# Channel sums of a graph layer's rows and squares: two PSUM accumulators over the pass instead of strided sums per group

### Which function is being tuned?

```python
msg = x[src] * edge_weight[:, None]
agg = segment_sum(msg, dst, 50000)
out = agg @ W_rel.T + b_rel + x @ W_root.T
mean, var = out.mean(axis=0), out.var(axis=0)      # per channel, over the nodes
out = (out - mean) * rsqrt(var + EPS) * gamma + beta
out = relu(relu(out) + x)
x = layernorm(x + out)                             # per node
```

### What was edited?

The sums are kept in two PSUM banks of 128 x 512. For each pair of rows VectorE adds `res` to `sum_ps` and the squares to `sq_ps`; after the last group the banks are copied to SBUF, TensorE sums them over the partitions with a ones column, and the two halves of each are added. The `part` buffers, the zero column, the strided reductions and the matmuls per group are gone. The fill of `g_in` is issued by ScalarE, at the head of its step, in place of VectorE.

```diff
@@ -1422,11 +1422,13 @@
             two_ident, bend_by = sb1("two_ident", [P, P]), sb1("bend_by", [P, 1])
             twice, rsq, var2, std2, rstd2 = (sb("twice", [P, G, C]), sb("rsq", [P, G]), sb("var2", [P, G]),
                                              sb("std2", [P, G]), sb("rstd2", [P, G]))
-        part, one_col, zero_col = sb("part", [P, 2, C], slots=2), sb1("one_col", [P, 1]), sb1("zero_col", [P, 1])
+        if not norm:
+            one_col, totals, first = sb1("one_col", [P, 1]), sb("totals", [P, 2 * C], slots=2), sb1("first", [1, 2, C])
         turn_ps = [ctx.enter_context(nc.psum_tensor(f"{name}_turn{n}", [P, 2, C], F32)) for n in range(PAIRS)]
         y_ps = [ctx.enter_context(nc.psum_tensor(f"{name}_y{n}", [P, 2, C], F32)) for n in range(PAIRS)]
         both_ps = [turn_ps, y_ps]
-        stat_ps = ctx.enter_context(nc.psum_tensor(f"{name}_stat", [P, 2 * C], F32))
+        if not norm:
+            sum_ps, sq_ps = (ctx.enter_context(nc.psum_tensor(f"{name}_{n}", [P, 2 * C], F32)) for n in ("sum", "sq"))
         T = lambda n, per=1, lead=0: Tally(nc, f"{name}_{n}", per, lead)
         loaded = [T(f"loaded{u}", 32) for u in range(SL)]
         gathered = [T(f"gathered{u}", 16 * G) for u in range(SL)]
@@ -1446,9 +1448,9 @@
         inverted = T("inverted", 2)
         kept = T("kept", 1)
         squared = T("squared", 1)
-        reduced = T("reduced", 2, lead=SL)
-        totalled = T("totalled", 1, lead=SL)
-        total = T("total", 1)
+        row_summed = T("row_summed", PAIRS, lead=SL)
+        sq_summed = T("sq_summed", PAIRS, lead=SL)
+        gathered_up, crossed, first_out = T("gathered_up"), T("crossed"), T("first_out")
         stored = [T(f"stored{u}", 16) for u in range(SL)]
         s_set = nc.alloc_semaphore(f"{name}_set")
         beat = nc.alloc_semaphore(f"{name}_beat")
@@ -1471,8 +1473,7 @@
 
             engine.wait_ge(*rows_used(g - SL))
             src = default[0:parts].unsqueeze(1).to_broadcast([parts, tiles, C])
-            copy = engine.copy if hyper else engine.tensor_copy
-            copy(g_in[u][0:parts, 0:tiles, :], src).then_inc(filled.sem, 1)
+            engine.copy(g_in[u][0:parts, 0:tiles, :], src).then_inc(filled.sem, 1)
 
         with nc.Block() as block:
             @block.sync
@@ -1509,10 +1510,7 @@
             def _(pe):
                 turned.open(pe)
                 mapped.open(pe)
-                totalled.open(pe)
                 pe.wait_ge(s_set, 1)
-                if not norm:
-                    pe.matmul(stat_ps[0:1, :], zero_col[:], part[0][:].rearrange("p s f -> p (s f)"), start=True, stop=False)
 
                 def turn_group(g, u, turn, parts, tiles):
                     pe.wait_ge(loaded[u].sem, loaded[u].at(turn))
@@ -1533,11 +1531,6 @@
                                 ins = pe.matmul(y_ps[n][0:parts, j % 2, :], x_T[u % 2][:, n, j % 2, h * P:h * P + parts],
                                                 matrix[:, h, :], start=(h == 0), stop=(h == H - 1))
                         ins.then_inc(mapped.sem, 1)
-
-                def total_group(g, u, turn, parts, tiles):
-                    pe.wait_ge(reduced.sem, reduced.at(g))
-                    pe.matmul(stat_ps[0:1, :], one_col[0:parts, :], part[u % 2][0:parts].rearrange("p s f -> p (s f)"),
-                              start=False, stop=False).then_inc(totalled.sem, 1)
 
                 def double_group(g, u, turn, parts, tiles):
                     pe.wait_ge(ready.sem, ready.at(g - 2))
@@ -1556,10 +1549,12 @@
                     if norm:
                         pipeline(pe, SL, (1, turn_group), (0, map_group))
                     else:
-                        pipeline(pe, SL, (1, turn_group), (0, map_group), (-1, total_group))
+                        pipeline(pe, SL, (1, turn_group), (0, map_group))
                 if not norm:
-                    pe.matmul(stat_ps[0:1, :], zero_col[:], part[0][:].rearrange("p s f -> p (s f)"), start=False, stop=True
-                              ).then_inc(total.sem, 1)
+                    for n in range(2):
+                        pe.wait_ge(gathered_up.sem, n + 1)
+                        pe.matmul(turn_ps[n][0:1, :, :].rearrange("p s f -> p (s f)"), one_col[:], totals[n][:],
+                                  start=True, stop=True).then_inc(crossed.sem, 1)
 
             @block.scalar
             def _(act):
@@ -1597,7 +1592,7 @@
                 def square(g, u, turn, parts, tiles):
                     at = (slice(0, parts), slice(0, tiles))
                     act.wait_ge(added.sem, added.at(g, all_added(tiles)))
-                    act.wait_ge(reduced.sem, reduced.at(g - 2))
+                    act.wait_ge(sq_summed.sem, sq_summed.at(g - 2))
                     act.activation(half[u % 2][at], res[u][at], ACT.Square).then_inc(squared.sem, 1)
                     store(g, u, parts, tiles)
 
@@ -1624,7 +1619,7 @@
                     pipeline(act, SL, (AHEAD, partial(fill, engine=act)), (1, bend), (-1, norm_rows), (0, root),
                              (-1, root_again), (-2, store_again))
                 else:
-                    pipeline(act, SL, (1, copy_turned), (0, square))
+                    pipeline(act, SL, (AHEAD, partial(fill, engine=act)), (1, copy_turned), (0, square))
                 for u in range(SL):
                     act.wait_ge(stored[u].sem, stored[u].at((NG - u) // SL))
                     if hyper:
@@ -1632,14 +1627,16 @@
 
             @block.vector
             def _(dve):
-                for t in (ready, added, reduced):
+                for t in (ready, added, row_summed, sq_summed):
                     t.open(dve)
-                dve.memset(part[0][:], 0.0)
-                dve.memset(zero_col[:], 0.0)
                 if hyper:
                     dve.tensor_scalar(two_ident[:], k.ident[:], 2.0, None, ALU.mult)
                     dve.tensor_scalar(bend_by[:], k.slope[:], -1.0, 1.0, ALU.mult, ALU.add)
-                dve.memset(one_col[:], 1.0).then_inc(s_set, 1)
+                if not norm:
+                    dve.memset(one_col[:], 1.0)
+                    dve.memset(sum_ps[:], 0.0)
+                    dve.memset(sq_ps[:], 0.0)
+                dve.memset(shift[0][:], 0.0).then_inc(s_set, 1)
                 dve.wait_ge(s_set, 1)
 
                 def add(g, u, turn, parts, tiles):
@@ -1727,19 +1724,31 @@
                                                 rstd2[u][0:parts, j:j + 1], None, ALU.mult)
                     ins.then_inc(scaled2.sem, 1)
 
-                def add_up_rows(g, u, turn, parts, tiles):
-                    at = (slice(0, parts), slice(0, tiles))
-                    dve.wait_ge(added.sem, added.at(g, all_added(tiles)))
-                    dve.wait_ge(totalled.sem, totalled.at(g - 2))
-                    dve.tensor_reduce(part[u % 2][0:parts, 0, :], res[u][at].rearrange("p j f -> p f j"),
-                                      mybir.AxisListType.X, ALU.add)
-
-                def add_up_squares(g, u, turn, parts, tiles):
-                    at = (slice(0, parts), slice(0, tiles))
-                    dve.wait_ge(squared.sem, squared.at(g))
-                    dve.tensor_reduce(part[u % 2][0:parts, 1, :], half[u % 2][at].rearrange("p j f -> p f j"),
-                                      mybir.AxisListType.X, ALU.add).then_inc(reduced.sem, 2)
-
+                def add_up_rows(g, u, turn, parts, tiles, n):
+                    if n >= npairs(tiles):
+                        return
+                    w = len(pair_tiles(n, tiles))
+                    if n:
+                        dve.wait_ge(row_summed.sem, row_summed.at(g, n))
+                    else:
+                        dve.wait_ge(row_summed.sem, row_summed.at(g - 1))
+                    dve.wait_ge(added.sem, added.at(g, n + 1))
+                    at = (slice(0, parts), slice(0, w * C))
+                    dve.tensor_tensor(sum_ps[at], res[u][0:parts, 2 * n:2 * n + w, :].rearrange("p j f -> p (j f)"), sum_ps[at],
+                                      ALU.add).then_inc(row_summed.sem, 1)
+
+                def add_up_squares(g, u, turn, parts, tiles, n):
+                    if n >= npairs(tiles):
+                        return
+                    w = len(pair_tiles(n, tiles))
+                    if n:
+                        dve.wait_ge(sq_summed.sem, sq_summed.at(g, n))
+                    else:
+                        dve.wait_ge(sq_summed.sem, sq_summed.at(g - 1))
+                        dve.wait_ge(squared.sem, squared.at(g))
+                    at = (slice(0, parts), slice(0, w * C))
+                    dve.tensor_tensor(sq_ps[at], half[u % 2][0:parts, 2 * n:2 * n + w, :].rearrange("p j f -> p (j f)"), sq_ps[at],
+                                      ALU.add).then_inc(sq_summed.sem, 1)
 
                 if hyper:
                     pipeline(dve, SL, (-1, reciprocals), (1, add), (-1, shifts), (-1, rstd_squared), (0, join),
@@ -1747,14 +1756,19 @@
```

(19 more changed lines are left out.)

### Where does the old version spend its time?

How to read it: one execution, slowest core, us unless ns; L and a number is a source line. 1 busy time by engine, 2 the same in 40 slices (tenths; PEclk the granted TensorE clock), 3 DMA queues, 4 the chain that set the end, 5 groups by cost and what they waited for, 6 DMA issues and landing times. The chain is left out here.

```text
span 6100.6 us, 87937 instructions
## 1 busy us (share of the span) xinstructions
PE 4685.5 (77%) x20762; PEld 3056.5 (50%) x20762; DVE 4689.8 (77%) x11129; ACT 2884.3 (47%) x5658; POOL 3632.0 (60%) x3345
## 2 busy tenths in 40 slices
PE   7899969999799887658656777676766488998665
PEld 2455434444388776547553222233333476676555
DVE  8999947666567644974577999687787578998998
ACT  0588823333267622223104777466666333333777
POOL 0477757777700076767676777688777676775000
PEclk9999979999899999679877888788888799999777
DMA  7222245555499876767676878555555476776998
GB/s 310 70 47 48 46 128 156 152 152 151 131 335 364 312 212 195 227 194 227 196 226 222 298 298 298 178 145 135 140 145 141 142 227 207 230 227 216 330 336 297
DMA packets 608830, 1234.41 MB, mean 202 GB/s; under 512 B 178196, under 2 KB 400294, under 8 KB 608708
## 3 DMA queue, kind: packets, MB, share of 16 engines
q1 hardware_dynamic: 263284, 480.55, 27.8%
q10 hardware_dynamic: 191856, 439.37, 18.7%
q0 software_dynamic: 153568, 313.14, 18.1%
HBM read 813.28 MB, written 492.25 MB: 214 GB/s over the span
## 5 line engine op out<-in xcount | busy, mean ns | idle before, releaser
L1501 POOL DMA_INDIRECT node_g<-sums,node_idx x782 | 882.8, 1129 | 279.2 <-issue 230.9
L918 DVE TENSOR_TENSOR_SCAN hyp_acc<-hyp_keep,hyp_acc,hyp_turn 128x512 f32<-128x512 bf16 x392 | 479.9, 1266 | 379.5 <-PE hyp_turn L874 379.5
L855 POOL DMA_INDIRECT hyp_rows<-sums,hyp_meta x588 | 591.2, 1005 | 246.8 <-issue 161.8
L855 POOL DMA_INDIRECT hyp_rows<-nodes,hyp_meta x196 | 197.2, 1006 | 521.0 <-DMA hyp_keep<-keep_dst 464.6
L874 PE MATMUL hyp_turn<-ident,hyp_rows 128*128 128x128 f32 x1568 | 281.6, 338 | 282.7 <-DMA hyp_rows<-sums,hyp_meta 222.8
L1612 ACT ACTIVATE node_res<-node_res,node_shift,node_rstd 128x256 f32<-128x256 f32 (+1 forms) x782 | 397.7, 587 | 70.2 <-DVE node_shift L1701 70.2
L874 PEld LDWEIGHTS hyp_turn<-ident,hyp_rows 128*128 128x128 f32 x1568 | 227.9, 174 | 342.7 <-DMA hyp_rows<-sums,hyp_meta 224.8
L887 PE MATMUL hyp_row<-w_W,hyp_acc 128*128 128x256 f32 x1568 | 362.9, 386 | 0.0
L594 POOL DMA_INDIRECT records_dst<-rec,rank x196 | 192.7, 983 | 283.2 <-ACT rank L524 230.8
L1533 PE MATMUL node_y<-w_Ws,node_x_T 128*128 128x256 f32 x1564 | 349.6, 380 | 0.3 <-DVE node_res L1659 0.3
L1533 PE MATMUL node_y<-wT_W_root,node_x_T 128*128 128x256 f32 x1564 | 349.2, 380 | 0.0
(11 more groups left out here) (416 smaller groups left out, 13540.1 us busy)
## 6 DMA issues: line engine op xcount, KB each, us to landing
sums<-hyp_res ACTq DMA_DIRECT2D x196, 512.0 KB
nodes<-node_res ACTq DMA_DIRECT2D x130, 768.0 KB
node_x<-nodes SPq DMA_DIRECT2D x130, 768.0 KB
att_spread<-expo SPq DMA_DIRECT2D x392, 128.0 KB
gat_spread<-expo SPq DMA_DIRECT2D x196, 256.0 KB, 5.1
delta<-fill_rows ACTq DMA_DIRECT2D x65, 768.0 KB
node_x<-in_x_dram SPq DMA_DIRECT2D x65, 768.0 KB
node_g<-delta SPq DMA_DIRECT2D x65, 768.0 KB
```

Source lines behind the costliest of these rows:

```text
L855: pool.indirect_dma_start(out=rows[u][:, t, :], out_offset=None, in_=table, in_offset=bass.IndirectOffsetOnAxis(ap=meta[u][:, IDX + t:IDX ...
L918: dve.tensor_tensor_scan(acc[u][:, h, :], keep[u][:], turn_ps[u % WB][:, h, :], acc[(u - 1) % SL][:, h, CH - 1:CH], ALU.mult, ALU.add).the ...
L1501: pool.indirect_dma_start(out=g_in[u][0:parts, j, :], out_offset=None, in_=sums, in_offset=bass.IndirectOffsetOnAxis(ap=idx[u][0:parts, j: ...
```

### How long did it take before?

| what | before |
|---|---|
| time, median of 3 runs (lowest to highest) | 6087.7 us (6080.07 to 6090.04) |
| profiled execution: own time, span | 6102.31 us, 6100.6 us |
| busy over the whole span: PE, DVE, ACT, POOL | 77%, 77%, 47%, 60% |
| stretch 5200 to 5300 us (inside the pass), busy us of 100: PE, DVE, ACT, POOL | 92.66, 99.59, 35.90, 77.95 |
| granted TensorE clock there | 1.00 |
| DMA share there | 0.71 |
| first gather of the pass, last gather of the pass (starts) | 5066.41 us, 5602.73 us |
| copy of the channel sums that ends the pass (start) | 5619.55 us |

### What was predicted before the run?

The prediction took VectorE to bound the last node pass before, and GpSimd's gathers after, at 7.86 us a group. Saving 25 us on 65 groups plus a shorter tail, about 27 of 6087.7 us, gave 6061 us, 8 times in 10 6051 to 6077.

### What happened to the run time?

About level: a run takes 0.44% less time than it did.

The changed kernel takes 6064.75 us (median of 7 runs, 6054.43 to 6068.99) against 6090.04 us for the kernel before in its 7 runs: ratio 0.9956, 95% interval 0.9945 to 0.9968. That is 25.3 us less. The profiled execution has a span of 6067.3 us.

What follows compares the result with a forecast made beforehand.

Steps and rivals of the forecast that it cites:

- GpSimd would set the pace at 7.86 us a group: Last node pass: six gathers of 1.01 us with 0.30 us between them make 7.86 us a group, the new pace.
- The fill lengthens a gather by 0.39 us, 25 us over the pass: Last node pass: VectorE's fill seems to stretch the sixth gather by 0.39 us; moving it saves 25 us on 65 groups.
- VectorE would need about 6 us a group: Last node pass: without strided reductions and fill, with six additions, VectorE needs about 6 us and no longer sets the pace.
- The tail, shorter by a few us less two or three for the final sums: End of last node pass: VectorE no longer lags behind the last gather, a few us less; new final sums cost two or three.
- The way to a slower kernel, a lower TensorE clock and the chain through ScalarE: Last node pass: lower clock stretches matmuls; chain through ScalarE and additions sets about 8.6 us a group, 6110 us; slower 0.07.
- TensorE did fit: Last node pass: without the ones-column matmuls TensorE has about 6.9 us a group at the full clock, so it fits.
- The sum of 27 us: Whole kernel: the gathers' 25 us and the shorter tail together save about 27 us of 6087.7.

### Why was the prediction right or wrong?

It gave 6061 us, 6051 to 6077; measured were 6064.75 us, 0.9956 (0.9945 to 0.9968) of before.

**Main cause.** The gain comes from moving the fill of the gather buffers from VectorE to ScalarE, and hardly from the accumulators. With that move alone, and the strided sums left as they were, the kernel took 6071.09 us, a ratio of 0.9964 (0.9952 to 0.9977). With the accumulators alone, the fill still on VectorE, it took 6093.73 us, 0.9991 (0.9982 to 1.0001). The fill did harm twice. It held GpSimd's gathers: 61 of 391 were lengthened, 25.3 us in all. And it filled VectorE: the sums, the additions and the fill together kept it busy 99.59 us of 100, at 8.27 us a group. Take away only the load (the accumulators alone), and the held gathers keep the pass at 551.5 us; take away only the hold (fill on ScalarE, but 0.96 us of PSUM copies given to VectorE in its place), and VectorE keeps it at 556.1 us. Before it was 555.0, after 527.4. The two harms do not add up. With the load alone a group took 8.271 us, which is what it took before; and before, 54 of the 61 long gathers took 1.40 to 1.45 us, which brings six gathers to just that step. With the hold alone the long gathers scatter from 1.11 to 1.72 us. So it seems that VectorE's load set the step before, and that the hold took up time in which the gathers would have waited; no run tests this.

**GpSimd would set the pace at 7.86 us a group: right.** In the changed kernel 391 gathers follow each other in 512.0 us, 1.31 us each, and VectorE waits for the gathered rows (114.6 us of the 410 us from 5150 to 5560).

**The fill lengthens a gather by 0.39 us, 25 us over the pass: right in sum, loose in detail.** The prediction read it from one gather of 1.40 us. The excess of the 61 is 25.3 us, 0.41 us each; most are like that one, but the excess runs from 0.3 to 0.8 us. What is fixed is the end, not the lengthening. A gather into which a copy begins, up to about 0.5 us after its start, ends 0.12 us after the copy (3 gathers in the trace of before); one that begins under a running copy ends 0.88 us after it (the other 58). An extra copy of the same shape that nothing waits for did the same to 64 gathers (pass 552.6 us), and 1.1 us of copies from PSUM in its place did it to none (529.7 us). The strided sums, 2.9 us each from SBUF to SBUF, did it to none either once the fill was on ScalarE. Whether it is the source or the size of a copy that matters was not separated. The hold agrees with the Trainium skill's page "SBUF — State Buffer": its section "SBUF: two separate sides" says that GpSimd cannot write a DMA's descriptors while VectorE copies float32 from SBUF to SBUF in the mode that uses two ports, and its section "A bandwidth-pool intuition that's wrong (but worth ruling out)" puts the release at about 115 ns after the end of VectorE's instruction. The 0.12 us agrees; for a gather that begins under the copy the rows show only its end, 0.88 us after the copy, and not when it was released.

**VectorE would need about 6 us a group: somewhat too high, and the two parts were not told apart.** Measured are 69.06 us of 100, or 5.4 of 7.86. The prediction took the strided sums and the fill off VectorE together and did not ask which of them it takes for VectorE to stop setting the pace. The sums did not have to go: with them and without the fill VectorE is busy 94.92 us of 100 at GpSimd's full pace. The prediction had the numbers (8.25 less 0.95 is 7.30, under 7.86) and did not do that subtraction.

**The tail, shorter by a few us less two or three for the final sums: right in sum.** From the end of the last gather to the next stage it is 17.7 us before and 15.4 us after. VectorE's last sum of the last group ended 11.9 us after the last gather before the change and 8.9 us after it with the change, 3.0 us less. What follows that sum took 5.8 us and takes 6.5, so the new final sums cost 0.7 us more and not two or three.

**The way to a slower kernel, a lower TensorE clock and the chain through ScalarE: not what happened.** The granted clock did fall, from 1.00 to 0.95 in the stretch from 5200 to 5300 us, in which TensorE now had gaps, and TensorE waited for the additions. But the additions waited for TensorE only 10.3 us in 410, and with the fill alone on ScalarE, where TensorE has fewer gaps and the clock 1.00, the gathers kept the same pace (513.1 us). So the clock cost nothing here. TensorE did fit, with 90.10 us of 100, or 7.1 a group. ScalarE took the fill at 1.46 us each and is busy 56 us of 100, or 4.4 a group.

**The sum of 27 us**: the pass became 27.6 us shorter, the medians 25.3 us.

### What carries over to other kernels?

Where an engine is full, subtract each part of a change by itself and compare with the next engine's pace: here a fill of 0.95 us sufficed, and 5.66 us of rewritten sums gave 3.3 us of pass in one pair of traces. GpSimd can be slowed without ever waiting in the profile, as here, where gathers took 1.40 us in place of 1.01 and the gaps between them stayed at 0.30; so look for gathers that are longer than their fellows and lay them beside VectorE's copies. Where such a float32 copy between SBUF buffers meets them and ScalarE has the time, try it there: here that took the long gathers from 61 to none.

### What did the hardware show beyond that?

The hold works both ways, and a gather holds a copy only in a part of its length. With the whole change and an extra copy of the old fill's shape on VectorE, from SBUF to SBUF, the timeline shows:

```profile
5197.34 1.01 POOL L1504 DMA_INDIRECT node_g<-sums,node_idx  x1 [0.30 <-issue]
5197.90 1.21 DVE L1731 COPY node_spare<-row_b_rel 128x1536 f32<-128x1536 f32 x1
5198.65 1.33 POOL L1504 DMA_INDIRECT node_g<-sums,node_idx  x1 [0.30 <-issue]
```

This copy begins 0.56 us into a gather of ordinary length and takes 1.21 us in place of 0.95; the next gather, begun under it, ends 0.87 us after it. Copies that began 0.6 to 0.8 us into a gather took 1.12 down to 0.95 us, as if held until about 0.8 us into it, and left that gather at 1.01 us. But a copy that began 0.25 us into a gather (at 5356.11 us of the same trace) took its usual 0.95 us and held the gather, which took 1.32 us. The Trainium skill's page "SBUF — State Buffer" says, in the section "Who interferes with whom", that whichever of the two issues first has the shared ports for its whole instruction. The second gather above agrees: it began under the copy and was held. The gathers that began first do not: they held a copy only until about 0.8 of their 1.01 us, and in their first half they gave way to it.

Left open: with the accumulators and the fill back on VectorE the lengthening added up to 23.8 us, and with the whole change and the extra SBUF copy to 24.5 us. Both are close to the 25.3 us of before, although VectorE was busy only 76 to 77 us of 100 there; how copy and gather settle against each other was not studied.
